# Two weighted blocks of four on GpSimd in the attention layer, with a wait for VectorE's product of the tile in front

### What does this kernel compute?

```python
def _L1_gnn_ref(x, adj_matrix, weight, att_src, att_dst):
    H = x @ weight.T
    alpha_src = jnp.sum(H * att_src[0], axis=-1)
    alpha_dst = jnp.sum(H * att_dst[0], axis=-1)
    C = alpha_src[None, :] + alpha_dst[:, None]
    Tau = adj_matrix.T * jnp.exp(jnp.maximum(0.2 * C, C))
    att_weights = Tau / jnp.sum(Tau, axis=1, keepdims=True)
    Z = adj_matrix.T * att_weights @ H
    return Z

h = jnp.maximum(_layernorm(x, axis=-1), 0.0)
x = x + _L0_gnn_ref(h, adj, ...)      # gated recurrent layer
h = jnp.maximum(_layernorm(x, axis=-1), 0.0)
x = x + _L1_gnn_ref(h, adj, ...)      # the layer of the change
h = jnp.maximum(_layernorm(x, axis=-1), 0.0)
x = x + _L2_gnn_ref(h, adj, ...)
h = jnp.maximum(_layernorm(x, axis=-1), 0.0)
x = x + _L3_gnn_ref(h, adj, ...)
```

### Which lines change?

The number of blocks in a tile that GpSimd multiplies goes from one to two. It does them as two instructions, each after its own weights are made, and both only after VectorE has done its product of the tile in front. VectorE's product covers the last two blocks in place of three. TensorE waits for GpSimd before the first and again before the second block, and for VectorE before the third.

```diff
-    WBUFS, PBUFS = 16, 8
+    WBUFS, PBUFS, POOL_P = 16, 8, 2
...
-                        if jb % B == 0:
-                            pe.wait_ge(pool_p_made, g * BLOCKS + jb + B)
-                        if jb % B == 1:
-                            pe.wait_ge(p_made, g * BLOCKS + jb + B - 1)
+                        if jb % B < POOL_P:
+                            pe.wait_ge(pool_p_made, g * BLOCKS + jb // B * B + (jb % B + 1) * (B // POOL_P))
+                        elif jb % B == POOL_P:
+                            pe.wait_ge(p_made, (g * TILES + jb // B + 1) * B)
...
-                nc.vector.tensor_tensor(att_p[:, q + 1:q + B, :], att_w[:, w + 1:w + B, :], ring[:, (jb // B) % SLOTS, 1:B, :],
+                nc.vector.tensor_tensor(att_p[:, q + POOL_P:q + B, :], att_w[:, w + POOL_P:w + B, :], ring[:, (jb // B) % SLOTS, POOL_P:B, :],
                                         ALU.mult).then_inc(p_made, B)
...
             def weighted(g, jb):
 
-                pool.wait_ge(w_made, g * BLOCKS + jb + 2)
-                if not (isinstance(g, int) and g * BLOCKS + jb < PBUFS):
-                    pool.wait_ge(att_mm, g * BLOCKS + jb + 1 - PBUFS)
-                g_.tensor_tensor(att_p[:, jb % PBUFS, :], att_w[:, jb % WBUFS, :], ring[:, (jb // B) % SLOTS, 0, :],
-                                 ALU.mult).then_inc(pool_p_made, B)
+                if not (isinstance(g, int) and g * BLOCKS + jb < B):
+                    pool.wait_ge(p_made, g * BLOCKS + jb)
+                for q in range(POOL_P):
+                    pool.wait_ge(w_made, g * BLOCKS + jb + q + 1)
+                    if not (isinstance(g, int) and g * BLOCKS + jb < PBUFS):
+                        pool.wait_ge(att_mm, g * BLOCKS + jb + q + 1 - PBUFS)
+                    g_.tensor_tensor(att_p[:, (jb + q) % PBUFS, :], att_w[:, (jb + q) % WBUFS, :],
+                                     ring[:, (jb // B) % SLOTS, q, :], ALU.mult).then_inc(pool_p_made, B // POOL_P)
```

### What did one profiled run look like?

One profiled execution on the slowest core, in us unless ns is written; L12 is line 12 of the kernel. 1 busy time (PEld: TensorE's weight loads), 2 busy tenths in 40 slices (PEclk: granted clock), 3 DMA queues, 4 the chain that ended last, 5 costly groups with the idle time before them and its releaser, 6 DMA issues. The chain is left out here.

```text
span 1283.6 us, 19428 instructions
## 1 busy us (share of the span) xinstructions
PE 1207.4 (94%) x5388; PEld 692.7 (54%) x5388; DVE 847.3 (66%) x1686; ACT 706.6 (55%) x1645; POOL 374.7 (29%) x334
## 2 busy tenths in 40 slices
PE   5999899999998999999999999999999999999995
PEld 4777777777776333333333346666655444444442
DVE  5665665655657989999999955666666444454442
ACT  5866666666666565566464345555545534444442
POOL 4644444444444222333323541111213100000000
PEclk9999999999999999999999999999999999999998
DMA  9999999999999557666676668888787677666661
GB/s 319 316 370 350 334 330 348 345 326 344 350 334 336 168 190 233 196 199 195 195 232 200 200 221 292 294 295 294 281 294 275 219 249 241 243 246 234 245 238 48
DMA packets 115531, 340.74 MB, mean 265 GB/s; under 512 B 7728, under 2 KB 17200, under 8 KB 99120
## 3 DMA queue, kind: packets, MB, share of 16 engines
q1 hardware_dynamic: 108672, 337.67, 76.9%
q10 hardware_dynamic: 6832, 2.76, 0.8%
HBM read 271.19 MB, written 69.21 MB: 265 GB/s over the span
## 5 line engine op out<-in xcount | busy, mean ns | idle before, releaser
L1061 DVE TENSOR_TENSOR t_lo<-t_ps,t_hi 128x512 fp32r<-128x512 f32 x256 | 171.7, 686 | 146.1 <-ACT t_hi L746 145.8
L457 PE MATMUL acc_ps<-att_p,nat_a 128*128 128x512 f32 x512 | 242.2, 609 | 19.5 <-POOL att_p L1212 10.8
L1009 DVE TENSOR_TENSOR t_lo<-ring,t_hi 128x1024 fp32r<-128x1024 f32 x128 | 162.1, 1268 | 128.2 <-ACT t_hi L679 123.7
L1182 POOL TENSOR_TENSOR t_out<-t_hi,t_lo 128x512 f32<-128x512 f32 x128 | 166.9, 1306 | 198.9 <-DVE t_lo L1061 186.3
L679 ACT ACTIVATE t_hi<-ring 128x1024 fp32r<-128x1024 f32 x128 | 134.9, 1055 | 137.9 <-DMA ring<-kept 137.8
L457 PEld LDWEIGHTS acc_ps<-att_p,nat_a 128*128 128x128 f32 x512 | 90.8, 190 | 164.4 <-issue 129.1
L746 ACT ACTIVATE t_hi<-t_ps 128x512 fp32r<-128x512 f32 x256 | 148.7, 601 | 35.5 <-PE t_ps L494 33.0
L494 PE MATMUL t_ps<-ident,ring 128*128 128x128 f32 x1024 | 156.3, 277 | 9.0 <-DMA ring<-in_adj_dram 9.0
L494 PEld LDWEIGHTS t_ps<-ident,ring 128*128 128x128 f32 x1024 | 130.4, 143 | 44.7 <-issue 9.8
L1052 DVE SCALAR_TENSOR_TENSOR att_w<-t_ps,exp_ms,ring 128x512 f32<-128x512 f32 x224 | 153.1, 739 | 0.0
L1212 POOL TENSOR_TENSOR att_p<-att_w,ring 128x512 f32<-128x512 f32 x64 | 84.1, 1315 | 220.6 <-DVE att_w L1052 202.1
(11 more groups left out here) (171 smaller groups left out, 1532.3 us busy)
## 6 DMA issues: line engine op xcount, KB each, us to landing
ring<-in_adj_dram SPq DMA_DIRECT2D x128, 1024.0 KB, 7.1
ring<-kept SPq DMA_DIRECT2D x128, 1024.0 KB, 4.8
kept<-t_out SPq DMA_DIRECT2D x128, 512.0 KB, 8.2
x_all<-in_x_dram SPq DMA_DIRECT2D x8, 256.0 KB, 9.0
out_dram<-x_new ACTq DMA_DIRECT2D x8, 256.0 KB, 5.5
w_nat<-in_L_gnn_W_ih_dram ACTq DMA_DIRECT2D x1, 192.0 KB, 4.2
w_nat<-in_L_gnn_W_hh_dram ACTq DMA_DIRECT2D x1, 192.0 KB, 6.7
w_nat<-in_L_gnn_W_msg_dram ACTq DMA_DIRECT2D x1, 64.0 KB, 2.9
```

What stands on the lines that cost most here:

```text
L457: nc.tensor.matmul(acc_ps[:, :], nat_a[:, jb, :], att_p[:, jb % PBUFS, :], start=jb == 0, stop=jb == BLOCKS - 1).then_inc(att_mm, 1)
L1009: nc.vector.tensor_tensor(split_slot(t_lo2, t_lo, k), ring[:, k % SLOTS, 2:B, :], split_slot(t_hi2, t_hi, k).bitcast(F32), ALU.subtract).t ...
L1061: nc.vector.tensor_tensor(t_lo[:, jb % LAG, :], t_ps[jb % LAG][:, :], t_hi[:, jb % LAG, :].bitcast(F32), ALU.subtract).then_inc(lo_ready, 1)
L1182: g_.tensor_tensor(t_out[:, k % 2, jb % B, :], t_hi[:, jb % LAG, :].bitcast(F32), t_lo[:, jb % LAG, :].bitcast(F32), ALU.add).then_inc(hal ...
```

### How long did it take before?

| | |
|---|---|
| median of three runs | 1284.08 us |
| the profiled execution: time / span | 1285.37 us / 1283.6 us |
| TensorE busy, of the span | 1207.4 us (94%) |
| VectorE busy | 847.3 us (66%) |
| GpSimd busy | 374.7 us (29%) |
| attention stage, 413.8 to 748.8 us: TensorE / VectorE / GpSimd busy | 317.35 / 307.86 / 107.14 us |
| the same stretch: granted TensorE clock / DMA share | 0.99 / 0.64 |

### What was predicted before the run?

TensorE was taken to bound the attention stage, idle mainly behind each group's tail. About 1.4 us gained a group, 10 us over seven, gave 1274 us, with a range of 1269 to 1281 us.

### Did it help?

The kernel now needs 0.74% less time.

The changed kernel takes 1273.64 us (median of four runs, 1273.15 to 1274.76) beside 1283.69 us for the kernel before (four runs, 1283.05 to 1286.56). The ratio is 0.9926, with a 95% interval of 0.9912 to 0.9940: 10 us less, of which the interval allows 7.7 to 11.3. The profiled execution has a span of 1272.0 us.

The account below looks back on a forecast made before the run.

Parts of the forecast that it names:

- The mechanism: Behind each group's tail: VectorE's shorter product and GpSimd's independent second block let TensorE start later work about 1.4 us earlier.
- two times for the third block: Behind the tail: TensorE starts the third block near 559.6 us before the change and at about 558.1 us after.
- Some 0.9 us of waiting: Behind the tail: about 0.9 us of TensorE's waiting stays in each group after the change.
- The earlier start of GpSimd: Behind the tail: GpSimd's first block, no longer waiting for the second block's weights, runs during the tail; 1.25 us wait goes.
- the wait of 1.25 us for GpSimd's block: Behind the tail, once a group: TensorE's idle time before GpSimd's block, forecast to go.
- elsewhere VectorE is ahead: Tiles not behind the tail: VectorE is ahead of TensorE, so what it saves there buys nothing.
- the forecast of 1.4 us: Behind the tail: TensorE starts the third block about 1.4 us earlier in each group, 10 us over seven.
- The sum: Attention stage: about 1.4 us a group, 10 us over seven groups, giving 1274 us.
- The strongest way to a slower kernel: GpSimd's pair spills over VectorE's product every tile; TensorE waits 0.1 to 0.2 us in 64 tiles: about 1290 us.
- the extra 1 us that was foreseen: Group's first tile, VectorE reading both operands from SBUF: a second GpSimd block may add another 1 us to 3.08 us.

### Why was the prediction right, and where its sum was not?

**The mechanism, right.** The prediction said that TensorE bounds the attention stage, that nearly all of its idle time lies once a group behind the tail (the end of the group in front, which TensorE and VectorE do within a group's second tile; the third of its eight tiles follows), and that only a shorter product of VectorE and a second block that doesn't depend on it bring the later work forward. The main cause of the 10 us is just that. Counted from the tail's reciprocal, TensorE began the denominator of the third tile at 10.21 us before (561.46 - 551.25) and begins it at 8.81 us now (553.65 - 544.84): 1.40 us less. (The prediction's own two times for the third block, 559.6 and 558.1 us, differ by 1.5 us; it went on with 1.4.) Some 0.9 us of waiting were to stay in a group, and about 1.0 us stays. The denominator in the kernel before:

```profile
561.46 1.07 PE L465 MATMUL t_ps<-att_w,exp_s 128*32 128x512 f32 x8
```

VectorE's product ends 0.54 us earlier (7.39 us behind the reciprocal before, 6.85 now), and the other 0.86 us come from the second block, which TensorE now does while the product still runs: three blocks stood behind the product, 2.78 us of TensorE, and now two, 1.91 us. With two blocks on GpSimd in the third and fourth tile of each group alone the kernel took 1274.49 us, beside 1274.13 us for the whole change and 1284.99 us for the kernel before in the same series. With two blocks in every tile but the third it took 1285.22 us, with the kernel before at 1283.96: nothing gained.

**The earlier start of GpSimd, right.** The prediction had the wait of 1.25 us for GpSimd's block go, and counted no gain for it apart from the product. With one block on GpSimd, started during the tail, the kernel took 1284.56 us against 1283.96; the wait for VectorE grew to 2.35 us.

**What the prediction passed over.** It looked at the third tile and held that elsewhere VectorE is ahead, so that its saving in other tiles buys nothing. That step holds for six of eight tiles of a full group. With the third tile alone the kernel took 1277.75 us: once TensorE is earlier, the fourth tile's product of 1.75 us stands in its way too and takes back 0.54 us a group. The change shortens that product as well, so the forecast of 1.4 us stood, by a saving that its reasoning had called worthless: that much was luck.

The step fails in the first group too. There VectorE also works on the end of the layer in front, and TensorE's transpose of that layer's last `h_new` waits for it. It comes 45.58 us after the one before in the kernel before, and as late with one block on GpSimd started early; 45.00 us with the third tile alone split, 45.02 with all but the third, and 44.08 with the whole change. So in this group the shortened products of other tiles pay as well, 1.5 us in all.

**The sum, right as a whole and wrong in its terms.** The prediction was 1.4 us times seven groups, 10 us, so 1274 us; 1273.64 us was measured. It was 1.39 us in six, 8.4 us. The seventh gave 1.4 us in its third tile as well (the denominator came 8.69 us behind the reciprocal in place of 10.08), but lost it and 0.5 us more in the fourth and fifth, for in the last group GpSimd also has powers for the next layer to compute (its L1237). TensorE, then GpSimd, in the last group of the changed kernel:

```profile
712.87 1.13 PE L457 MATMUL acc_ps<-att_p,nat_a 128*128 128x512 f32 x2 [0.21 <-POOL att_p L1215]
715.08 2.84 PE L457 MATMUL acc_ps<-att_p,nat_a 128*128 128x512 f32 x6 [1.08 <-POOL att_p L1215]
```

```profile
711.53 3.49 POOL L1215 TENSOR_TENSOR att_p<-att_w,ring 128x512 f32<-128x512 f32 x2
714.98 1.67 POOL L1237 TENSOR_TENSOR dinv<-dinv,mhalf 128x8 f32<-128x8 f32 x1
716.62 9.33 POOL L1215 TENSOR_TENSOR att_p<-att_w,ring 128x512 f32<-128x512 f32 x6
```

There GpSimd runs without a pause and TensorE waits 1.3 us for its pair. The 1.5 us of the first group, which the prediction had left out, made up for most of this. That the whole came out within 1 us is luck in part: one term was too large by about 2 us, and one of 1.5 us was missing.

**The strongest way to a slower kernel, didn't come.** The prediction feared that GpSimd's pair spills over VectorE's product. It does by a little: where the pair ran from 552.16 to 554.69 us, the product begun at 554.24 took 1.53 us in place of 1.22. In the group's first tile, where VectorE reads both operands from SBUF, three blocks took 4.10 us where they took 3.08, the extra 1 us that was foreseen. In a full group both end in VectorE's slack: it is idle for 2.9 us ahead of the tail, more than the 2.3 us of before.

**The wait in the change's title decides nothing.** Without GpSimd's wait for VectorE's product the kernel took 1273.50 us, within the changed kernel's own spread (1273.07 to 1275.29 us).

### What carries over to other kernels?

Moving work from a busy engine to an idle one pays only where its end is waited for: look for the one or two instructions a period on which the bounding engine stands, and count them, not the engine's busy time. After the first exposed wait has shrunk, look again at the next one, since the bounding engine comes to it earlier. Not every period is alike. In the first group, where VectorE had other work too, its saving paid in more tiles; in the last, where GpSimd had, the split lost 0.5 us net.

### What did the runs show of the hardware?

VectorE and GpSimd hinder each other only in some pairs of instructions. Beside a GpSimd product of two SBUF operands, VectorE's weights took 0.74 us each when one operand lay in PSUM, as at other times; with both in SBUF three took 4.10 us beside two GpSimd blocks, and that pair took 3.18 us in place of 2.51, so both paid. Between two products the one that started second paid: VectorE's product started 0.2 us ahead of GpSimd's block kept its 1.21 us, and the block took 2.13 in place of 1.27 us; started 0.45 us before GpSimd's pair was done, the product took 1.53 us and the pair kept its 2.53 us.

The Trainium skill, page "SBUF — State Buffer", section "Who interferes with whom", says that a VectorE instruction with two SBUF inputs contends with a GpSimd instruction that reads SBUF, that one with at most one SBUF input outside the two-port modes does not, and that "Issue order, not op shape, decides who blocks". On which pairs contend the traces agree, by the 0.74 us and the 4.10 us above. On the order they agree in both cases with VectorE's product (2.13 us for GpSimd's block, 1.53 us for the product); beside the weights, where both engines paid, no order is read.

TensorE's granted clock fell behind a wait in some places and not in others like them. With two blocks on GpSimd in every tile but the third, TensorE waited 2.35 us for VectorE behind a tail; then the clock was 0.66 from 599 to 604 us, six matmuls took 4.26 us where they took 2.84, and the group 42.32 us. Behind the same wait in the other groups they took 2.84 us and the group 40.91.
